# Convolutional attention block with a routed feed-forward layer: epilogue parts placed between v's last four taps, and row maxima placed around the normalising products

## The edit

In `normalise`, for q and k, row maxima are placed between the inverse root and the product with it, and those between product and addition now go as far as step 4 behind the centring. In `front`, taps 1 to 4 of v (tap 0 is ScalarE's) come first, with row maxima up to step 21; each of taps 5 to 8 is then followed by row maxima up to a given step and by one part of the epilogue.

```diff
@@ normalise(ty, g), q and k @@
                     dve.wait_ge(gain_done, 4 * g + 2 * (ty + 1))
+                    maxima(g - 1, shift_of(g) + CENTER_AT[ty] + 3)
                     step(nc.vector.tensor_tensor(src, src, by, ALU.mult))
                     yv = cent[ty][:, :, :, :]
-                    maxima(g - 1, shift_of(g) + CENTER_AT[ty] + (3 if ty else 2))
+                    maxima(g - 1, shift_of(g) + CENTER_AT[ty] + 4)
                     nc.vector.tensor_tensor(yv, yv, shift[:, ty, :, :].unsqueeze(1).to_broadcast([P, NT, GH, HD]),
                                             ALU.add).then_inc(affine_done, 1)
@@ front(g) @@
-                convolve(2, g, 1, TAPS, shift_ + V_AT, shift_ + CENTER_AT[2])
+                convolve(2, g, 1, TAPS - 4, shift_ + V_AT, OUT_AT)
+                for part in range(4):
+                    convolve(2, g, TAPS - 4 + part, TAPS - 3 + part)
+                    maxima(g - 1, OUT_AT + part + (1 if g == 1 else 0))
+                    epilogue(2 * (g - 1), part)
 
                 for n in range(EARLY_FROM, STEPS):
                     maxima(g - 1, n + 1)
...
                     if n == shift_ + ROOT_AT[1] + 1:
                         normalise(2, g)
-
-                    if g and OUT_AT <= n < OUT_AT + 4:
-                        epilogue(2 * (g - 1), n - OUT_AT)
-
```

## The computation

```python
# x: (1, 32, 32, 384), 12 heads of 32 channels, T = 1024 tokens
qkv = _ln_c(x) @ w_qkv.T + b_qkv                 # per head: 32 x 32 images of q, k, v
q = layer_norm(dwconv3x3(q, w_pool_q), g_q, b_q) # 9 taps, then a norm over the head's 32 channels
k = layer_norm(dwconv3x3(k, w_pool_k), g_k, b_k)
v = layer_norm(dwconv3x3(v, w_pool_v), g_v, b_v)
attn = (q * scale) @ k.T + rel_h + rel_w         # relative terms from q
o = softmax(attn) @ v + q
x = x + (o @ w_proj.T + b_proj)
...
t = t + ffn(_ln_t(t))                            # 9 experts, each token's own and a common one
```

## Where the time went without the edit

| | before |
|---|---|
| median of three runs | 788.87 us |
| profiled execution, its own time | 784.9 us |
| its span | 783.3 us |
| TensorE matmul busy | 703.5 us (90%) |
| VectorE busy | 536.8 us (69%) |
| ScalarE busy | 360.7 us (46%) |
| granted TensorE clock, mean | 0.966 |
| row maxima (line 1632), VectorE | 192 instructions, 123.3 us |
| taps (line 1653), VectorE | 74 instructions, 88.1 us |

### Its profile

The page is one execution under the profiler, slowest core; times in us unless marked ns, Lnnn a source line. Parts: engine busy times, 40 slices in busy tenths (PEclk is TensorE's granted clock), DMA queues, the critical chain, the costliest instruction groups (busy, mean ns, idle before and its releaser), DMA issues. The chain is left out here.

```text
span 783.3 us, 11458 instructions
## 1 busy us (share of the span) xinstructions
PE 703.5 (90%) x4168; PEld 393.3 (50%) x4168; DVE 536.8 (69%) x802; ACT 360.7 (46%) x653; POOL 88.6 (11%) x120
## 2 busy tenths in 40 slices
PE   4697888998898889899988998999999999999984
PEld 3362323532333432332232555545888878888762
DVE  5899688979789888868635473563266566575665
ACT  4652434574345565344726232050365564555640
POOL 3400201010021010124001000400000000000004
PEclk9988989999999999999999799999999999999998
DMA  4127510273120257056310110582389999999745
GB/s 123 19 83 151 95 26 15 87 121 87 23 53 8 89 105 182 13 129 204 100 67 0 34 58 1 211 305 69 139 313 373 360 357 362 343 373 361 286 139 164
DMA packets 109683, 118.06 MB, mean 151 GB/s; under 512 B 59389, under 2 KB 101897, under 8 KB 109513
## 3 DMA queue, kind: packets, MB, share of 16 engines
q1 hardware_dynamic: 106537, 110.90, 44.6%
q0 software_dynamic: 2016, 6.10, 2.3%
q10 hardware_dynamic: 1088, 0.52, 0.4%
HBM read 91.06 MB, written 13.86 MB: 134 GB/s over the span
## 5 line engine op out<-in xcount | busy, mean ns | idle before, releaser
L1490 ACT ACTIVATE prob_T<-S 128x512 f32<-128x512 f32 x192 | 104.7, 596 | 130.2 <-PE S L983 130.0
L1632 DVE TENSOR_REDUCE row_max<-AUX 128x1 f32<-128x512 f32 x192 | 123.3, 684 | 34.2 <-PE AUX L964 33.2
L983 PE MATMUL S<-stack_q,stack_k 128*128 128x512 f16 x384 | 101.1, 387 | 4.5 <-issue 2.6
L964 PE MATMUL AUX<-stack_k,stack_q 128*128 128x512 f16 x192 | 73.4, 406 | 27.0 <-DVE row_max L1632 21.1
L1653 DVE SCALAR_TENSOR_TENSOR conv<-image,taps,conv 128x1024 f32<-128x1024 f32 (+2 forms) x74 | 88.1, 1191 | 12.9 <-ACT conv L1332 6.0
L1794 DVE SCALAR_TENSOR_TENSOR w_lo<-stage,w_hi 128x1536 f16<-128x1536 f32 x48 | 81.9, 1754 | 18.5 <-ACT w_hi L1422 18.5
L1873 DVE TENSOR_SCALAR hh<-gelu 128x512 f16<-128x512 f32 x69 | 29.4, 426 | 84.0 <-ACT gelu L1548 72.6
L964 PEld LDWEIGHTS AUX<-stack_k,stack_q 128*128 128x128 f16 x192 | 18.8, 99 | 109.7 <-DVE row_max L1632 50.6
L1132 PE MATMUL DEN<-w_hi,hh 128*128 128x384 f16 x204 | 66.5, 326 | 4.9 <-DVE w_lo L1794 2.4
L1422 ACT ACTIVATE w_hi<-stage 128x1536 f16<-128x1536 f32 x48 | 68.5, 1504 | 2.7 <-DMA stage<-in_L_ffn_W 2.6
L1132 PE MATMUL DEN<-w_lo,hh 128*128 128x384 f16 x204 | 66.5, 326 | 0.0
(11 more groups left out here) (239 smaller groups left out, 984.3 us busy)
## 6 DMA issues: line engine op xcount, KB each, us to landing
w<-in_L_ffn_W SPq DMA_DIRECT2D x48, 768.0 KB, 6.3
stage<-in_L_ffn_W SPq DMA_DIRECT2D x48, 768.0 KB, 7.2
rel_rows<-rel_or_w SPq DMA_DIRECT2D x12, 392.0 KB, 2.5
slot_in<-bp_row SPq DMA_DIRECT2D x15, 192.0 KB, 2.4
normed_or_o<-slot_in SPq DMA_DIRECT2D x15, 192.0 KB, 7.3
slot_out<-normed_or_o POOLq DMA_DIRECT2D x14, 192.0 KB, 5.7
rel_or_w<-rel_rows SPq DMA_DIRECT2D x20, 128.0 KB, 3.2
rel_or_w<-in_L_conv_w_qkv SPq DMA_DIRECT2D x3, 576.0 KB, 4.3
```

Of the source, the lines that this page charges most:

```text
L964: nc.tensor.matmul(bank[:, :], stack_q1[p][:, r, t * P:(t + 1) * P], stack_k1[p][:, r, h * HALF:(h + 1) * HALF], start=True, stop=True).th ...
L983: mm = nc.tensor.matmul(S[:, u % SB, :], k[:, r, t * P:(t + 1) * P], q[:, r, h * HALF:(h + 1) * HALF], start=(k is not stack_k2), stop=(k ...
L1490: nc.scalar.activation(prob_T[:, N % PROBS, j, :], S[:, u % SB, :], ACT.Exp).then_inc(probs_ready, 1)
L1632: nc.vector.tensor_reduce(row_max[:, r, t, h:h + 1], AUX[b][:, :], AX.X, ALU.max).then_inc(aux_done[b], 1)
```

## Expected

VectorE was taken to set the pace where the change acts. First epilogue 3.4, second 1.7, q's products 0.8, less 1.2 for k, gave +4.7 us, of which 4 were taken: 793.0 us, range 788.0 to 797.0.

## On the chip

Change in run time: +0.28%.

The kernel took 789.87 us (median of 20 runs, 785.50 to 792.85) against 787.55 us for the kernel before in the same rounds (median of 20). The ratio is 1.0028, with a 95% interval of 1.0015 to 1.0041: slower by about 2.2 us (1.2 to 3.2).

A forecast was written before the change was run, and what follows sets the result against it.

The forecast's parts named there:

- within 0.3%: Outcome case for the whole kernel: time changes by no more than 0.3% either way, chance 0.22.
- The first maxima of group 1's v come 4.3 us later: First epilogue, front of group 1: 7.3 us of new waiting, less 3.37 and about 0.5 us given back, net +3.4 us.
- The second epilogue costs 1.7 us: Front of group 2: the 2.98 us wait goes, but the last tap moves some 4.8 us later; estimated +1.7 us.
- Given back are the waits before the centrings: Before v's second centrings in groups 1 and 2: waits of 3.37 and 2.98 us vanish, credited against the new waiting.
- A second pair of maxima ahead of q's addition: Normalising products of q: normalised queries come about 2.6 us later, giving back the early bank's gain; +0.4 us per group.
- For k in group 2 an early bank saves 1.2 us: Normalising product of k, group 2: maxima ahead of it free a bank earlier, -1.2 us; group 1 has none to move.
- Later slack may absorb some: Allowance on the whole sum: of +4.7 us only 4 are taken, since later slack may absorb some.

## Afterwards

### Why the prediction had the direction right and the size wrong

The prediction said: slower, 4.1 us above the 788.87 us measured before, at 793.0. Measured was a slowdown of 0.28% (interval 0.15 to 0.41%), about 2.2 us, to 789.87 us. That is just inside "within 0.3%", to which the prediction gave a chance of 0.22; it gave 0.64 to more than that.

The main cause of the slowdown is the place of the epilogue's parts between the last taps of v. There VectorE has no idle time to give (it was busy for 22.28 of the 22.70 us from v's first maxima to the second centring in the kernel before) and TensorE is already waiting for it. A part put there moves the row maxima behind it: TensorE's wait for the first maxima in group 1 grew from 1.55 to 5.98 us, and the second centring came 3.3 us later, although the wait of 3.37 us just ahead of it was gone. The other part of the change, maxima around the normalising products of q and k, does not slow the kernel: alone it took 785.76 us, ratio 0.9976 (0.9953 to 1.0000). With only the epilogue's parts moved the ratio was 1.0005 (0.9975 to 1.0035), which by itself shows nothing; the two other comparisons of kernels with and without this part give +0.33% and +0.4 to 0.5%, each uncertain by about 0.3% by an estimate from the intervals. In the traces of four kernels with the new place and three with the old one, the new place costs 1.8 us on average, of which 0.4 us is one slow stretch that does not belong to it. So it is shown that this part costs time, and its size is known only roughly, about 2 us.

That it is the place and not the splitting is shown by time: with the same four parts one per step behind all taps, where VectorE had been waiting for TensorE, the kernel took 778.02 us, ratio 0.9887 (0.9845 to 0.9928).

Point by point:

- *The first maxima of group 1's v come 4.3 us later, and the next two rounds add 3.0 us; with the wait before the centring gone, net 3.4 us.* Right up to the second centring. TensorE's wait there grew from 1.55 to 5.98 us, by 4.43, and from a common event ahead of it to the second centring the kernel needed 40.74 us instead of 37.41, +3.33.
- *The second epilogue costs 1.7 us: the wait of 2.98 us goes, the first centring comes some 4.8 us later.* Right up to the same place. From a common event to the first centring it took 31.11 us instead of 26.24, +4.87, and to the second 34.69 us instead of 32.96, +1.73.
- *Given back are the waits before the centrings, 3.37 us and 2.98 us.* This is the step that failed, a term that was mis-sized. In the kernel before, TensorE ran slowly behind these waits, and this goes with them. From the second centring to the end of the stretch, three kernels with the old place took 23.61 to 24.94 us in group 1 and 15.17 to 17.90 in group 2; four with the new place took 21.95 and 15.09. On average that is 2.1 and 1.5 us more given back, 3.6 us in all (1.69 and 1.58 us between the traces of the kernel before and the kernel after). With two reciprocals left out of the kernel before, so that both waits vanish, it became 12.4 us faster (9.2 to 15.5), where the waits together are 6.35 us; the stretches around them fell by 5.6 and 4.6 us.
- *A second pair of maxima ahead of q's addition gives back all that the first pair gains, and 0.4 us more, in each group.* Right in mechanism: q's transposes waited 2.93 and 3.32 us for the addition and began 0.70 and 0.74 us later. With that second pair behind the addition again, they began 0.50 and 0.46 us earlier than in the kernel before, and with the old epilogue the kernel took 784.27 us, 0.9956 (0.9935 to 0.9977).
- *For k in group 2 an early bank saves 1.2 us.* Right: the wait fell from 2.03 to 0.78 us.
- *Later slack may absorb some, so 4 of 4.7 us are taken.* No later slack was seen in the traces. The 4.7 us lack the 3.6 us of clock behind the two centrings, against which q's transposes cost 0.3 us more in each group than forecast: by these terms about 1.7 us, an estimate, for the 2.2 measured (1.2 to 3.2).

The clock is seen in the windows of the kernel before (from, to, length; busy time of TensorE, its weight loads, VectorE, ScalarE and GpSimd with their instructions; then the granted clock, 1.00 being 2.4 GHz and 0.50 being 1.2; DMA share and GB/s):

```profile
182.00:204.70 22.70, 16.70 (x94) 5.77 (x94) 22.28 (x32) 8.74 (x17) 0.00 (x0) 1.00 0.13 34
204.70:210.00 5.30, 5.28 (x24) 2.69 (x25) 3.05 (x5) 1.35 (x3) 0.00 (x0) 0.68 0.00 0
210.00:216.00 6.00, 6.00 (x28) 2.06 (x30) 4.07 (x9) 2.55 (x5) 1.92 (x1) 1.00 0.36 67
```

Behind the 3.37 us without work, that ended at 204.72, the clock is 0.68 on average for 5.3 us: (1 - 0.68) x 5.3 = 1.7 us, the time that was missing in this trace. The Trainium skill, "TensorE: Matmul & The Clock Gate", section "HAM oscillation — how this bites in real kernels", describes this: a wait between two bursts of matmuls can bring the array back to its lower clock, so that the next burst starts slow. The trace agrees, with 0.68 behind a wait of 3.37 us: the cost of this wait is the wait and the slow work behind it.

Why then did the new wait of 5.98 us not cost its clock as well? The windows of the kernel after:

```profile
184.80:190.90 6.10, 0.17 (x1) 0.00 (x0) 5.96 (x6) 0.92 (x2) 0.00 (x0) 0.81 0.21 79
190.90:196.00 5.10, 5.05 (x16) 1.09 (x16) 5.03 (x6) 0.49 (x1) 0.00 (x0) 0.56 0.00 0
196.00:202.00 6.00, 4.46 (x25) 1.01 (x24) 5.86 (x11) 1.68 (x4) 0.00 (x0) 1.00 0.00 0
```

The clock did fall, to 0.56 for 5.1 us, and TensorE was busy for 5.05 us of them. But VectorE was busy for 5.03 us of the same stretch: it set the pace. The same 5.5 us behind this wait in two other kernels with the new place, first the one with only the epilogue's parts moved, then the change run once more:

```profile
188.00:193.50 5.50, 4.73 (x16) 0.93 (x16) 5.43 (x8) 1.08 (x2) 0.00 (x0) 0.70 0.00 0
189.70:195.20 5.50, 5.47 (x16) 1.10 (x16) 5.43 (x7) 0.71 (x2) 0.00 (x0) 0.52 0.00 0
```

The clock was 0.70 in the one and 0.52 in the other, and VectorE was busy for 5.43 us in both. A later wait of TensorE, of 1.13 us in both, ended 9.19 us after the wait of 5.98 us had ended in the first kernel and 9.21 us in the second: where the clock was higher, TensorE only waited longer in between (0.56 and 0.21 us, where the other shows no wait). So here the clock behind a wait cost time only where TensorE was the limit afterwards. It was behind the centrings, and it was not between the taps.

### What to carry to other kernels

Put extra work of the helping engine where that engine was itself waiting, shown by the brackets of its own timeline, and not where the engine that it serves is already waiting for it; the same four parts cost about 2 us between the taps of v and saved 8.9 us one per step behind them, both against all four together behind them. Price a wait of TensorE with the work behind it: read the lengths of like instructions after the wait, and add what they are longer, if TensorE is the limit there. When work is put ahead of a result that another engine needs soon (here q's addition), count that result's delay as well as the bank that is freed.

### What was not expected of the hardware

The clock behind a wait of the same length is not the same in every trace. Behind the wait of 2.98 us before the second centring of v in group 2, whose code is the same in three kernels with the old epilogue, eight products took 2.05 us in the kernel before and 2.04 us with one pair of maxima moved ahead of q's product, but 1.13 us with a second pair ahead of q's addition. The stretch around this centring took 49.63, 50.85 and 48.14 us. It may be part of why runs of one kernel differ by several us (783.38 to 790.44 for the kernel before beside the change), which was not tested, and it is why a single trace can misprice a change of 2 us: from the traces of the kernel before and the kernel after alone the products' part was expected to cost 1.4 us, and it measured 0.9976.
